# Two-layer graph network on one core: chunk 0 gathered as 196 packed tiles, four message banks, and a rank chain cut into pieces

## What was changed

Chunk 0 gets the layout of chunks 2 and 3 (`PACKED = (0, 2, 3)`): its blocks are ordered, 196 tiles are gathered into a ring of 32 slots, and TensorE takes each tile's address from `slot_off`. For this the start runs the longer chain for chunk 0, `step_tiles(0)`, and after the sort `turn_index(0)` and `tile_index(0)`. ScalarE's refills remain for chunk 1 alone. Messages use banks 2 to 5 in phases 0, 2 and 3, and banks 2 and 3 in phase 1 as before. The rank chain is cut into pieces that are dealt to single steps, with its TensorE parts and the minima moved by some steps; `keys` and `positions` of chunk 2 move from phase 0's groups 5 and 10 to the end of the phase. VectorE's loops of phases 0 and 2 and GpSimd's of phase 0 are written out. To make room, `bias0`, `before`, `ew_f` and `ew16` move into the part of the rows ring that is used last, and the finished blocks into the ring itself.

```diff
+    PACKED = (0, 2, 3)
...
-        def message_bank(u):
-            return bank[2 + u // 2 % 2][:, u % 2 * D:(u % 2 + 1) * D]
+        def message_bank(m, t):
+            pair = t // 2 + (T // 2 if m == NS - 1 else 0)
+            return bank[2 + pair % (2 if m == 1 else 4)][:, t % 2 * D:(t % 2 + 1) * D]
+
+        def message_ring(m, t):
+            return RING if m == 1 or m == 2 and t < RING else 2 * RING
...
-            for s in range(CH):
-                with pool.Fori(0, TI) as i:
-                    for u in range(U):
-                        if u % RF == 0:
-                            pool.wait_ge(s_idx, i * (U // RF) + (u // RF + s * (T // RF) + 1))
...
+            def packed_gathers(s, table):
+                pool.wait_ge(s_index, s + 1)
+                for t in range(TG):
+                    g = nth(s) * TG + t
+                    if t % RF == 0:
+                        before_t = t + RF - 1 - RR
...
+                        if before_t >= 0:
+                            pool.wait_ge(s_msg, m * T + min(T - 1, before_t + NB - 1) + 1)
+                        pool.nop(nofuse=True)
+                    pool.indirect_dma_start(
+                        out=ring_rows(s)[:, g % RR, :], out_offset=None, in_=table[:, :],
+                        in_offset=bass.IndirectOffsetOnAxis(ap=idx[s % 2][:, t:t + 1], axis=0),
+                    ).then_inc(s_rows[g % RR], 16)
...
-                    if m < CH and u % RF == RF - 1:
-                        act.wait_ge(s_msg, i * U + (u + 1 + m * T))
...
+                    if u % RF == RF - 1:
+                        if m == 0 and last:
+                            act.wait_ge(s_msg, i * U + (u + 1))
+                            if u == RF - 1:
+                                act.wait_ge(s_index, 2)
+                            refill(1, u + 1 - RF, u + 1 - RF)
...
             def rank_chain(s, u):
-                if u == 1:
-                    block_edges(s)
-                if u == 6:
-                    order_keys(s)
-                if u == 12:
-                    begin_blocks(s)
-                if u == 18:
-                    step_tiles(s)
+                if 1 <= u <= 3:
+                    block_edges(s, u - 1)
+                if u == 5:
+                    order_keys(s, 0)
+                if u == 8:
+                    order_keys(s, 1)
+                if 12 <= u <= 17:
+                    begin_blocks(s, u - 12)
+                if u == U + 1:
+                    step_tiles(s, 0)
+                if u == U + 2:
+                    step_tiles(s, 1)
...
             def place_side(s):
                 def side(i, u):
-                    if u in (3, 9, 15):
-                        take_places(s, i * 3 + (u // 6 - (TU + 1) * 3))
+                    if i == TU + 1:
+                        rank_chain(s, U + u)
+                    if u in (7, 13, 19):
+                        take_places(s, (i - TU - 1) * 3 + u // 6 - 1)
...
                     rank_chain(s, u)
-                    if s == CH and u == 3:
-                        keys(s)
...
-                message_group(m, 0, first=True, sort=sort, side=side)
-                with dve.Fori(1, TU) as i:
-                    message_group(m, i, sort=sort, side=side)
+                for i in range(TU):
+                    message_group(m, i, first=i == 0, sort=sort, side=side)
...
                 message_group(m, TI - 1, last=True, side=last_side(m, last_places(m + 2) if rank else None),
                               summed=summed)
+                if rank:
+                    keys(m + 2)
+                    positions(m + 2)
...
-            count_ahead(0)
-            tile_counts()
-            V.sem_inc(s_colend, 1)
-            natural_blocks()
+            block_edges(0)
+            order_keys(0)
+            begin_blocks(0)
...
-            tile_offsets(0)
+            step_tiles(0)
...
             decode_index(0)
+            turn_index(0)
+            tile_index(0)
             decode_local(0)
...
-                if u % 2 == 0:
-                    pe.wait_ge(s_acc, t + 3 - RING + m * T)
-                TE.matmul(message_bank(u), oh_m[:, u % OR, :], rows1_flat[:, ds(slot, D)],
+                if u % 2 == 0 and t + m * T >= message_ring(m, t):
+                    pe.wait_ge(s_acc, t + 3 - message_ring(m, t) + m * T)
+                TE.matmul(message_bank(m, t), oh_m[:, u % OR, :], rows_flat[m][:, ds(slot, D)],
...
-                    if u == 15:
+                    if u == 18:
                         step_tiles(s)
-                if TU < i < SI and u in (0, 6, 12):
+                if TU < i < SI and u in (4, 10, 16):
                     spread_places(s, (i - TU - 1) * 3 + u // 6)
```

More of the change, by code:

```diff
@@ L91, in gnn_kernel, with nth @@
     back_rows = scattered.rearrange("(p t) k -> p (t k)", p=P)
+    def nth(s):
+        return PACKED.index(s)
     def col0(s):
@@ L196, in gnn_kernel @@
         begin_end_i = sb("begin_end_i", [NB, 2], i32)
-        slot_off = [sb(f"slot_off{k}", [1, T], i32) for k in range(CH)]
+        slot_off = [sb(f"slot_off{k}", [1, T], i32) for k in range(len(PACKED))]
         tile_col = sb("tile_col", [P, 2])
@@ L209, in gnn_kernel @@
         idx_ring = sb("idx_ring", [P, U], i32)
-        rows = sb_under("rows", [P, U, D])
+        rows0 = sb_under("rows", [P, RR, D])
+        rows = rows0[:, RR - U:RR, :]
+        before = sb_over("rows", "before", [P, P], f32, off=U * D * 4)
+        bias0 = sb_over("rows", "bias0", [P, D], f32, off=U * D * 4 + P * 4)
+        past_bias = U * D * 4 + P * 4 + D * 4
+        ew_f = sb_over("rows", "ew_f", [EP, EC], f32, off=past_bias)
+        ew16 = [sb_over("rows", f"ew16_{k}", [EP, EC], bf16, off=past_bias + EC * 4 + k * EC * 2) for k in range(2)]
+        assert past_bias + EC * 8 <= RR * D * 4
         w0_sb = sb_over("rows", "w0_sb", [P, KC, D], f32)
@@ L266, in gnn_kernel, with ring_rows @@
         index_tiles = bank[SB[0]][:, 2 * P:2 * P + TG]
-        def done_block(k):
-            return done_first[:, k, :] if k < U else done_last[:, k - U, :]
+        def ring_rows(s):
+            return rows1 if s >= CH else rows0
         def table_bank(q):
@@ L446, in _ @@
             for s in range(CH, NS):
[L447 to L459, removed]
+                packed_gathers(s, table1)
         @block.scalar
@@ new lines, in order_keys @@
+            def order_keys(s, piece=None):
+                if piece in (None, 0):
+                    late = 2.0 ** 20 if s in PACKED else 0.0
+                    iota_q = iota_q16[0:NB, 0:3, :].rearrange("p a q -> p (a q)")
+                    V.tensor_scalar(order_row[:, :], iota_q, float(NB - 1), late, ALU.is_equal, ALU.mult)
+                    step(V.tensor_scalar(order_col[:, :], part[0:NB, :], float(NB - 1), late, ALU.is_equal, ALU.mult))
+                    V.tensor_tensor(order_row[:, :], order_row[:, :], iota_q, ALU.add)
+                    step(V.tensor_tensor(order_col[:, :], order_col[:, :], part[0:NB, :], ALU.add))
+                if piece in (None, 1):
+                    dve.wait_ge(s_keyrow, s + 1)
+                    V.scalar_tensor_tensor(key_row[:, :], RANK[0:NB, 208:208 + KP], 32.0, order_row[:, :], ALU.mult, ALU.add)
+                    step(V.scalar_tensor_tensor(key_col[:, :], ahead[0:NB, CC - 1:CC], 32.0, order_col[:, :],
+                                                ALU.mult, ALU.add))
+                    step(V.tensor_scalar(fewer[:, :], key_row[:, :], key_col[:, 0:1], None, ALU.is_gt))
+                    own = ahead[0:NB, CC - 1:CC] if s in PACKED else col_f[0:NB, 0:1]
+                    V.tensor_scalar(lie_before[:, :], fewer[:, :], own, None, ALU.mult).then_inc(s_fewer, 1)
@@ L1327, in group @@
                 for u in range(U):
-                    if m < CH:
-                        message(m, i, u, first)
+                    if m not in PACKED:
+                        message(i, u)
                     else:
@@ L1374, in _ @@
                 count_block(0, b)
-            through_block()
+            key_rows(0)
+            begin_blocks(0)
             for j in range(PAIRS):
```

266 lines of the change are left out of this document (117 added, 149 removed).

## The program it belongs to

```python
h = jnp.maximum(_layernorm(x), 0.0)                       # layer 0
support = h @ L0_weight
x = x + segment_sum(support[src] * edge_weight[:, None], dst, 3125) + L0_bias
h = jnp.maximum(_layernorm(x), 0.0)                       # layer 1
xt = jnp.einsum('ni,rio->rno', h, L1_weight)              # a table of 8 x 3125 rows
x = x + jnp.maximum(segment_sum(xt[edge_type, dst], src, 3125) + L1_bias, 0.0)
```

## The kernel as it stood

| | |
|---|---|
| Median of 3 runs | 1305.94 us |
| Profiled execution, its own time | 1309.25 us |
| Its span, first to last instruction | 1307.5 us |
| Mean granted TensorE clock | 0.925 of full speed |
| Busy: TensorE / VectorE / ScalarE / GpSimd | 1022.4 / 990.9 / 752.1 / 908.0 us |
| Phase 0, first message to first message of phase 1 | 164.8 to 472.1 us |
| Phase 1, first message to last | 472.1 to 779.8 us |
| Phases 2 and 3, first gather to end | 803.4 to 1307.5 us |

### Its profile

How to read it: one execution, slowest core, us unless ns; L and a number is a source line. 1 busy time by engine, 2 the same in 40 slices (tenths; PEclk the granted TensorE clock), 3 DMA queues, 4 the chain that set the end, 5 groups by cost and what they waited for, 6 DMA issues and landing times.

```text
span 1307.5 us, 24085 instructions
## 1 busy us (share of the span) xinstructions
PE 1022.4 (78%) x5311; PEld 732.6 (56%) x5311; DVE 990.9 (76%) x3416; ACT 752.1 (58%) x2039; POOL 908.0 (69%) x921
## 2 busy tenths in 40 slices
PE   5588867786887869998899997777777676776665
PEld 3578746665666647876677775444545432343333
DVE  7899899998888888876787765777777755555554
ACT  4999579995788548887588735767666300000000
POOL 1878577777777677777567623777777777777775
PEclk9999969997999979999999998999899979778887
DMA  4011233333333654666456664333333334444443
GB/s 146 2 31 39 45 101 101 101 99 100 97 97 100 89 158 145 190 198 181 129 182 184 169 132 137 104 104 106 104 105 105 105 112 119 117 117 117 117 121 90
DMA packets 83402, 150.29 MB, mean 115 GB/s; under 512 B 18262, under 2 KB 56628, under 8 KB 83300
## 3 DMA queue, kind: packets, MB, share of 16 engines
q0 software_dynamic: 42400, 109.49, 32.3%
q1 hardware_dynamic: 40900, 39.55, 9.0%
HBM read 115.90 MB, written 32.99 MB: 114 GB/s over the span
## 4 chain that ended last, share of the span: by engine, by line
PE 39%; DVE 19%; POOL 13%; issue 13%; DMA 9%; ACT 4%; DVEq 3%; ACTq 0%; POOLq 0%; SPq 0%
POOL rows L456 13%; PE bank L1304 12%; PE bank L1440 10%; DMA rows<-table,idx 8%; PE bank L1295 7%; PE bank L1323 7%; DVE x_sb L925 4%; DVE oh_t L860 3%; ACT oh_f L502 3%; DVE oh_m L910 2%; DVE oh_p L848 2%; DMA x_sb<-in_x_dram 1%; DVEq L917 1%; DVE oh_f L853 1%; DVE oh_m L913 1%
## 5 line engine op out<-in xcount | busy, mean ns | idle before, releaser
L440 POOL DMA_INDIRECT rows<-table,idx_ring x440 | 436.3, 992 | 172.4 <-issue 123.9
L456 POOL DMA_INDIRECT rows<-table,idx x392 | 373.9, 954 | 160.9 <-issue 143.8
L1323 PE MATMUL bank<-rows,oh_m 128*128 x880 | 333.0, 481 | 139.6 <-DMA rows<-table,idx 69.7
L925 DVE TENSOR_TENSOR x_sb<-x_sb,bank 128x256 f32 x880 | 364.4, 414 | 9.6 <-PE bank L1323 5.6
L1295 PE MATMUL bank<-oh_t,oh_f 125*128 125x220 bf16 x2425 | 352.1, 264 | 14.8 <-DVE oh_t L860 14.1
L1304 PE MATMUL bank<-rows,oh_m 128*128 128x256 f32 x880 | 287.2, 413 | 88.4 <-DVE x_sb L925 87.4
L502 ACT ACTIVATE oh_f<-oh_p,ew_part 125x128 bf16<-125x128 f16 x800 | 307.5, 681 | 32.2 <-DVE oh_p L848 29.5
L1295 PEld LDWEIGHTS bank<-oh_t,oh_f 125*128 125x128 f16 (+1 forms) x2425 | 263.9, 119 | 103.9 <-ACT oh_f L502 17.2
L502 ACT ACTIVATE oh_f<-oh_p,hi 125x128 f16<-125x128 f16 x400 | 269.9, 675 | 74.4 <-DVE oh_p L848 74.4
L1323 PEld LDWEIGHTS bank<-rows,oh_m 128*128 128x128 f32 x880 | 159.5, 219 | 264.9 <-issue 256.6
L860 DVE TENSOR_SCALAR oh_t<-iota_t,pos_t 125x220 bf16<-125x220 f16 x725 | 217.0, 312 | 77.7 <-PE bank L1323 38.7
(11 more groups left out here) (210 smaller groups left out, 715.5 us busy)
## 6 DMA issues: line engine op xcount, KB each, us to landing
table<-stage SPq DMA_DIRECT2D x100, 256.0 KB, 2.9
rows<-table,idx_ring POOLq DMA_INDIRECT x440, 2.9
rows<-table,idx POOLq DMA_INDIRECT x392, 2.7
table<-stage SPq DMA_DIRECT2D x25, 128.0 KB, 1.8
x_sb<-in_x_dram SPq DMA_DIRECT2D x1, 3072.0 KB
out_dram<-done_first SPq DMA_DIRECT2D x20, 128.0 KB
w_sb<-in_L_gnn_weight_dram SPq DMA_DIRECT2D x2, 1024.0 KB, 12.8
scattered<-pay,place POOLq DMA_INDIRECT x75
```

Of the source, the lines that this page charges most:

```text
L440: pool.indirect_dma_start(out=rows[:, u, :], out_offset=None, in_=table0[:, :], in_offset=bass.IndirectOffsetOnAxis(ap=idx_ring[:, u:u + 1 ...
L456: pool.indirect_dma_start(out=rows1[:, g % RR, :], out_offset=None, in_=table1[:, :], in_offset=bass.IndirectOffsetOnAxis(ap=idx[s % 2][:, ...
L925: V.tensor_tensor(acc[:, ds(off, D)], acc[:, ds(off, D)], message_bank(u), ALU.add).then_inc(s_acc, 1)
L1323: TE.matmul(message_bank(u), oh_m[:, u % OR, :], rows1_flat[:, ds(slot, D)], start=True, stop=True).then_inc(s_msg, 1)
```

## Forecast, written ahead of the run

No engine bounds the whole: VectorE and TensorE hold each other through two banks in phase 0, TensorE bounds phase 1, gathers phases 2 and 3. Terms sum to -24.7: 1284.6 on the profiled execution, 1281 on the median; range 1266 to 1301.

## Timing with the edit

New time over old: 0.9739, so faster.

The changed kernel takes 1273.34 us (median of 4 runs, 1271.98 to 1274.42) against 1306.01 us for the kernel before on the same chip: ratio 0.9739, 95% interval 0.9719 to 0.976. The forecast was 1281 (1266 to 1301), so direction and range held and the time came out 8 us lower. The profiled execution took 1271.98 us, its span is 1270.2 us.

A forecast was written before the change was run, and what follows sets the result against it.

The forecast's parts named there:

- A: Start of phase 0: the longer order chain, tile steps and index packing after the sort cost +6.8 us.
- B: Phase 0, loop start to group 5: with four banks and packing, groups take 24.1 us; 127.8 becomes 122.9, -4.9 us.
- C: Phase 0's groups 5 and 6: chain pieces spread over steps and keys() leaving give 56.0 for 68.63 us, -12.6.
- D: Phase 0's groups 7 to 9: take_places three steps after their matmuls, 71.6 for 78.91 us, -7.3.
- E: Phase 0's last group and the switch to phase 1: keys() and positions() of chunk 2 stand there, +0.6 us.
- F: Phase 1's groups 5 and 6: the rank chain in the same pieces, 61 for 68.34 us, -7.3.
- neither half pays by itself: Phase 0's groups 1 to 3: banks give pace, packing gives gathers for it (1.318 to 1.174 us a message); neither pays alone.
- the waits live in TensorE's queue: Rival, chance 0.08: TensorE's in-order work holds messages back, four banks change nothing, only the start's +6.8 remains, 1312.7 us.
- 2.85 are free: Start: of 4.1 us added, 2.85 cost nothing because VectorE already waited that long for ScalarE's deviation.
- Starving: Rival, chance 0.04: phase 0's gathers slow further beside a VectorE with fewer pauses; at 1.6 us each, about 1312 us.

The follow-up runs named there:

- VectorE lightened: The changed kernel with phase 0's additions over half the columns: 1266.11 us, ratio 0.9675 to the kernel before.
- the lightest kernel: The changed kernel with phase 0's additions over half the columns and without ScalarE's third product: 1266.27 us, ratio 0.9676 to the kernel before.

## Looking back

### Why the prediction held, and where it did not

| Term | Forecast | Measured | |
|---|---|---|---|
| A, start | +6.8 | +7.8 | loop at 178.43; 6.9 on the mean of all traces |
| B, groups 0 to 4 | -4.9 | -16.9 | 127.8 to 110.9 |
| C, groups 5 and 6 | -12.6 | -14.7 | 68.63 to 53.88 |
| D, groups 7 to 9 | -7.3 | -9.4 | 78.91 to 69.55 |
| E, last group, switch | +0.6 | +2.4 | 26.15 to 28.56 |
| F, phase 1's groups 5 and 6 | -7.3 | -6.7 | 68.34 to 61.60 |
| Everything else | 0 | +0.2 | rest of phase 1 -0.7, phases 2 and 3 +0.9 |
| Sum | -24.7 | -37.3 | profiled spans; medians say -32.7 |

**The claim that neither half pays by itself** is shown for groups 1 to 3, of which the prediction made it: 72.36, 77.86, 73.40 and 67.97 us for neither, banks, packing, both. For the whole kernel it held in the time (1299.94 us with the banks alone against 1300.24), but not for that reason alone: up to message 200 the banks won 11 us, and the last group lost 10 of them to rows that came late and landed beside the weights of layer 1. The rival that the waits live in TensorE's queue is ruled out, since two banks put 32 us back.

**B failed in size**, and this is the step that made the forecast 8 us too high. "Four engines between 22.5 and 23.5 don't mesh perfectly: I take 24.1" took four figures for floors, and each gave way.

- ScalarE's 22.8 (60 products at 0.38): in the changed kernel its products start 0.375 us apart, and 0.364 with VectorE lightened (98 of them between 181.5 and 217 us), 21.8 a group. Leaving out a third of them changed nothing.
- VectorE's 23.1: its busy time fell from 69.15 to 67.56 us for the same work. The 231 instructions that start in these groups add up to 89.9 us before and 90.1 after, so neighbours overlap more where fewer waits stand between them (6.2 us of idle time before, 0.4 after).
- GpSimd's 23.5: one gather in 1.285 us in groups 1 to 4, not 1.318, so 22.9.
- TensorE's 22.5 held 2.7 us for a tile address in a register. This term is nothing: a matmul of a message takes 397 ns in these groups against 395 before. The 481 ns of the earlier trace rows were read in phases 2 and 3, where the granted clock was 0.89 (806 to 1200 us) and not 1.00.

Of the 16.9 us, groups 1 to 3 hold 7.4, of which written-out loops account for 3.0 (75.33 in the earlier trace rows against 72.36), a part that the forecast did not have at all. Group 4 holds 3.4. Another 6.1 lie between the loop's start and message 20 (26.5 us before, 20.4 after, 26.7 with two banks packed), where the forecast had +2.4 for the way from loop to message. That is partly bookkeeping: when message 20 starts, five messages are not yet added up with four banks, and two before. At the first message of phase 1 it is two in both, so E gives this part back.

**C and D came near in size for the wrong reason in phase 0, which is luck.** "The pieces spread this over steps, and each wait on TensorE gets three steps of distance" is worth 0.03 us there. The kernel before with four banks and its chain still whole already does the two groups in 54.1 us, and with two banks groups 7 to 9 take 80.1 us in spite of the later places, so D is the banks' too. Four banks let TensorE go on through a chain of 4 us (five messages ahead and not two), and VectorE finds its results ready. The pieces pay in phase 1, and there F's size is shown (7.9 us of trace, 6.6 of median). That the two banks of phase 1 are why they pay there is likely and not shown: no run has the chain whole with two banks in a packed phase 0, and with pieces and two banks its groups 5 and 6 still take 59.2 us.

**A was right in sum, with parts that were off.** The 1 us that it seems short lies in the scatter: the loop starts between 176.72 and 178.80 us in the eight traces with this start, between 170.63 and 171.02 in the three with the start of before, and the means are 6.9 apart. One sub-step failed: "2.85 are free, because VectorE waited that long for ScalarE's deviation". ScalarE's square root itself waits for VectorE's statistics, which the longer chain delays, so only 1.1 us of the wait was spent (1.72 remain) and the reciprocal came 2.6 us later, not 1.3. Moving the statistics removes the wait. Against it stand the sort, which took 1.0 us less in all eight traces, for a reason that was not looked for, and the turn of the index, 3.1 us where 3.6 was forecast (the terms listed there add up to 3.9). The first gather came at 168.97 (168 forecast).

**E**: VectorE is busy 26.8 of 28.6 us, so its added work sets the end, and TensorE's 9.72 us of idle time is a symptom: filling it gained nothing. Two signs of being right did not come: this gap was to be 6 to 8 us, and the clock in groups 5 and 6 of phase 0 was to be 1.00 and was 0.90.

**F and phases 2 and 3** came as forecast. **Starving** did not come, but its engine is the next one. By the page of the Trainium skill cited in the prediction (SBUF — State Buffer, "SBUF: two separate sides") GpSimd cannot write descriptors while certain VectorE operations hold the ports. The trace does not bear out that a fuller VectorE holds it up more: a gather came every 1.285 us beside a VectorE busy 99%, 1.274 beside 96% (loops out, groups 1 to 3), 1.318 beside 92%, and 1.32 beside 86% in the lightest kernel.

### What to carry to other kernels

A busy share is no floor where instructions overlap: take work away from the engine and see whether the stretch moves. Two halves of an edit whose limits lie close together (buffers and transfers here) must be costed together, since each alone may give nothing. Deeper buffering and finer pieces can cure the same wait: with four banks the pieces added nothing in phase 0, so the two should not be summed.

### What the hardware showed that was not expected

A hardware loop on VectorE cost 1 us for each pass of 20 steps: 25.1 against 24.1 us a group, with VectorE's busy time the same (69.15 and 69.34 us) and less idle time in the written-out form (3.0 us in three groups against 6.2). Which part of the loop costs it was not isolated. Busy time is elastic on engines whose instructions overlap: a product of ScalarE, about 0.7 us long, took 0.375 us from one to the next in the changed kernel, 0.364 with VectorE lightened, and 0.392 of busy time (47.03/120) without the third product. And a gather's landing depends on what else moves: beside the two weight loads the two gathers whose landing the trace gives took 14.4 and 10.6 us from issue to landing, against 2.7 to 4.0 for the 21 before them.
